# Two layer norms folded into the stages behind them, in a kernel of four chained layers

## The chip, the cores and the metric

One Trainium2 chip, all 8 of its cores; each core computes one of the 8 batch elements and the cores exchange nothing. The metric is the device time of the slowest core in microseconds (us). Most executions of a kernel agree within 0.3%. All arithmetic that matters here is float32.

## The reference, cut to what matters

Four layers are chained: a small non-local block, a 16-head attention with statistics, a decoder block (layer L2 below), and a recurrent block. The change touches L2 only, on a core's 128 tokens of width 256:

```python
def layernorm(x, scale, bias):
    m = jnp.mean(x, axis=-1, keepdims=True)
    v = jnp.mean(jnp.square(x - m), axis=-1, keepdims=True)
    return (x - m) * jax.lax.rsqrt(v + EPS) * scale + bias

ln_out = layernorm(hidden_states, ln1_s, ln1_b)
q, k, v = jnp.split(ln_out @ w_qkv + b_qkv, 3, axis=-1)
ctx = merge_heads(attention(split_heads(q), split_heads(k), split_heads(v), ltor_mask))
x = hidden_states + ctx @ w_ao + b_ao
ln_out = layernorm(x, ln2_s, ln2_b)                      # layer norm 1 of the kernel (from 0)
q = ln_out @ w_q + b_q
k, v = jnp.split(encoder_states @ w_kv + b_kv, 2, axis=-1)
ctx = merge_heads(attention(split_heads(q), split_heads(k), split_heads(v), cross_mask))
x = x + ctx @ w_co + b_co
ln_out = layernorm(x, ln3_s, ln3_b)                      # layer norm 2 of the kernel
return x + gelu(ln_out @ w1 + b1) @ w2 + b2              # w1: 256 x 1024
```

`attention` has 16 heads of width 16: scores / 4, times the mask, minus 10000 where masked, softmax, times the values.

## The kernel before

One program per engine, written out by hand in one file. The order on each engine is the order of the text, and the engines meet only through named semaphores (`then_inc`, `wait_ge`). Nothing is scheduled by a planner. All weights are loaded once by 25 DMAs that SyncE issues in the first 30 us. Every stage works on one tile of 128 tokens by 256 channels, so there is no loop over tiles to hide behind: nearly the whole kernel is one chain of dependent steps. TensorE is given filler matmuls (`keep_warm(n, bank)`, line 1015: n bf16 matmuls of zeros, 128 by 128 by 256) in the places where it would wait.

The part that the change touches, in order of time:

- Layer norm i (`ln` on VectorE, lines 764 to 776; `ln_scale` and `ln_turned` on ScalarE; `turn_ln` on TensorE): statistics of the rows (L766, L768), square root on ScalarE (L519), reciprocal (L770), the normalized rows XH (L771), two transposes on TensorE (L1209), and then the scale and shift per channel while the transposed halves LNT are written, half 0 by ScalarE (L525) and half 1 by VectorE (L775).
- Self attention `attention(0)`, then layer norm 1, then cross attention `attention(1)`. Queries from LNT (L1222); their copies into QT, masked by the parity of the head, by VectorE (L781) and ScalarE (L531); scores in four groups of heads (L1252); `masked` (L790), the fill with -10000 (`filled` L796 on VectorE, `fills` L410 on GpSimd), the maxima (L802), the exponentials on ScalarE (L542), transposes of the probabilities in four groups k (L1293), their copies by VectorE (L820), the contexts (L1270), and the 1/sum of each head brought in by a transpose (L1276) and a product (CT2, L826).
- The output projection (L1307) adds CT2 times WO onto the residual with its bias, which was put into the bank AO before (L1286). The result feeds the next layer norm and, with the next bias added, becomes the next residual (X3B, X4B).
- After layer norm 2: the residual is put into a bank (L1320), 16 matmuls with W1 (L1326) fill four banks, ScalarE applies the gelu with the bias b1 (L562), and 8 matmuls with W2 (L1332) add up. Layer norm 3, which belongs to the next layer, follows; ahead of its statistics VectorE makes two small copies (L875).

Of the kernel before, what the change touches and what calls it, by code (L numbers as in the profile page):

```python
# [8 lines left out]
F32 = mybir.dt.float32  # L9
# [20 lines left out]
G = 4  # L30
# [21 lines left out]
AO_BANK = 3  # L52
# [8 lines left out]
LATE = 10  # L61

# [25 lines left out]
def four_layers(nc, first, cols, rows, kv_mask, bits, enc, masks, wh, wo, w_ff1, w_ff2, w3, maa_w1, maa_w2, td_w1, td_w2,  # L88
                sel, gather, out):
    with ExitStack() as stack:  # L90
# [44 lines left out]
        def rv(name):  # L135
# [11 lines left out]
        cell_act = sb("cell_act", [P, 8])  # L147
        X0S = sb("X0S", [P, N])
# [27 lines left out]
        SD = sb("SD", [P, 2, 128])  # L176
        XM = sb("XM", [P, N])
# [20 lines left out]
        XH = sb("XH", [P, 5, N])  # L198
# [5 lines left out]
        V2 = sb("V2", [P, 2, H2, 2 * D2])  # L204
        SM, PT2 = (AREA[:, i * 2 * H2 * C:(i + 1) * 2 * H2 * C].rearrange("p (a h c) -> p a h c", a=2, h=H2) for i in range(2))
# [45 lines left out]
        pg_mm, pg_ready, mt_mm, mt_ready, at_mm, at_ready, th_mm, th_ready, y_mm, x1_ready = (  # L251
            sem(s) for s in ("pg_mm", "pg_ready", "mt_mm", "mt_ready", "at_mm", "at_ready", "th_mm", "th_ready", "y_mm", "x1_ready"))
        mask_ready, k_mm, kp_ready, ks_mm, ks_act = (
            sem(s) for s in ("mask_ready", "k_mm", "kp_ready", "ks_mm", "ks_act"))
        v_mm, v_ready, vsq_ready, ve_ready = sem("v_mm"), sem("v_ready"), sem("vsq_ready"), sem("ve_ready")
        q_mm, qp_ready, qs_mm, qs_act = (
            sem(s) for s in ("q_mm", "qp_ready", "qs_mm", "qs_act"))
# [103 lines left out]
        def _(pool):  # L361
# [6 lines left out]
            g.memset(V2[:, :, :, :], 0.0).then_inc(cleared, 1)  # L368

# [6 lines left out]
            g.tensor_copy(IDENT_B[:, :], IDENT[:, :]).then_inc(ident_b_ready, 1)  # L376

# [44 lines left out]
            last.then_inc(v2_ready, 1)  # L422
            pool.wait_ge(fill_ready, 1)
            fills(0)
            fills(1)
# [24 lines left out]
        def _(act):  # L450
# [10 lines left out]
            act.wait_ge(mt_mm, 1)  # L461
            s.activation(MT[:, :], PS[0:CI, 1, 0:CI], ACT.Copy, scale=1.0 / N).then_inc(mt_ready, 1)
            act.wait_ge(cols_in, 16)
            act.wait_ge(th_mm, 1)
            s.activation(TH[:, :], PS[0:CI, 2, 0:N], ACT.Identity, bias=cv("theta_b", 0, CI)).then_inc(th_ready, 1)
            act.wait_ge(at_mm, 1)
            s.activation(AT[:, :], PS[0:CI, 1, CI:CI + 128], ACT.Copy).then_inc(at_ready, 1)
# [46 lines left out]
            s.activation(VE[:, :], PS[:, 7, 0:N], ACT.Copy).then_inc(ve_ready, 1)  # L514

            def ln_scale(i):

                act.wait_ge(ln_var, i + 1)
                s.activation(VEP[:, i:i + 1], BMV[:, i, 1:2], ACT.Sqrt, bias=(eps if i < 4 else eps_of_double)[:, :]).then_inc(ln_std, 1)  # L519
# [7 lines left out]
            def attention(a):  # L527

                act.wait_ge(qe_mm, 2 * a + 2)
                for par in range(2):  # L530
                    s.activation(QT[:, a, 2 + par, :], PS[:, 5, 0:C], ACT.Identity, scale=cv("parity", par),  # L531
                                 bias=cv(("bq_self", "bq_cross")[a], 2 + par)).then_inc(qt_act, 1)
# [21 lines left out]
            ln_turned(0, ("ln1_s", "ln1_b"))  # L554
            attention(0)
            ln_turned(1, ("ln2_s", "ln2_b"))
            attention(1)
            ln_turned(2, ("ln3_s", "ln3_b"))
            s.activation(cell_act[:, 3:4], eps[:, :], ACT.Gelu_apprx_tanh)
            for o in range(FF // P):  # L560
                act.wait_ge(ff_mm, o // 2 + 1)
                s.activation(HF[:, o, :], PS[:, 4 + o // 2, (o % 2) * C:(o % 2 + 1) * C], ACT.Gelu_apprx_tanh,  # L562
                             bias=cv("b1", o)).then_inc(ff_act, 1)
# [61 lines left out]
        def _(dve):  # L625
# [6 lines left out]
            v.memset(eps_of_double[:, :], 4 * EPS)  # L632
# [241 lines left out]
            for i in range(2):  # L874
                v.tensor_copy(LNX[:, 3 + i, :, 0:1], ENC[:, :, 1 - i:2 - i])  # L875
# [120 lines left out]
        def _(pe):  # L996
# [220 lines left out]
            def attention(a):  # L1217
# [16 lines left out]
                if a == 0:  # L1234
                    of_keys(0)
# [325 lines left out]
```

## Time and profile before

| | us |
|---|---|
| median of 3 runs | 121.92 (121.42 to 122.06) |
| profiled execution, its own time | 121.76 |
| span of its slowest core (core 6) | 120.0 (cores 117.8 to 120.0) |
| TensorE busy in the span | 106.5 (89%) |
| VectorE, ScalarE, GpSimd busy | 76.2, 66.0, 24.3 |

The profile lists for every engine its instructions with start and duration. A float32 matmul shows as two records on TensorE (PE), each with a weight load (PEld) of its own; a transpose shows as one. The end of a matmul is modelled, and the records overlap, so the distance from start to start is the cost of one in a row of them. Fillers count as busy time: of TensorE's 106.5 us, 35.7 are fillers. "Idle before" in brackets is the time that the engine stood still ahead of an instruction, with what released it.

### The profile page before, as it was taken

The page shows a single profiled execution, that of the slowest core. Times are in us where ns is not written, and L with a number is a line of the kernel's source. Part 1 is how long each engine was busy: PE and PEld are TensorE (multiplying, and loading weights), DVE is VectorE, ACT ScalarE, POOL GpSimd, SP SyncE. Part 2 cuts the span into 40 slices and gives each one's busy share as a digit, 9 for nine tenths or more (in the row PEclk, how much of TensorE's full clock was granted, in tenths as well). Part 3 has the DMA queues.
Part 4 walks back from the last instruction along what each step waited for, and adds up shares of the span by engine and source line. Part 5 has one row for each costly group of instructions (what it writes and reads, how often), then busy time and mean ns, then how long its engine had stood idle before and what let it go on. Part 6 is the DMA issues. An engine that isn't in the chain of part 4 may idle for free.

```text
span 120.0 us, 2472 instructions; the slowest of 8 cores (117.8 to 120.0 us)
## 1 busy us (share of the span) xinstructions
PE 106.5 (89%) x942; PEld 74.8 (62%) x942; DVE 76.2 (64%) x206; ACT 66.0 (55%) x184; POOL 24.3 (20%) x49
## 2 busy tenths in 40 slices
PE   6959989999999797879888889899899999998790
PEld 4835635554367475545665547698677999575480
DVE  4028869988276657995659993400739599953732
ACT  2202187888865218997365987675284733231560
POOL 4001203323840502500006200000006419100000
PEclk9999999999999999999999999999999999999999
DMA  2176899999996100000000000000000000000001
GB/s 85 25 188 168 230 306 299 305 326 304 360 311 273 54 2 0 0 0 5 0 0 0 0 5 0 0 0 0 5 0 0 0 5 8 0 0 0 0 0 44
DMA packets 4094, 9.93 MB, mean 83 GB/s; under 512 B 1041, under 2 KB 2674, under 8 KB 3698
## 3 DMA queue, kind: packets, MB, share of 16 engines
q1 hardware_dynamic: 4072, 9.77, 26.1%
q8 instruction: 7, 0.11, 0.4%
q14 instruction: 5, 0.04, 0.1%
q10 hardware_dynamic: 10, 0.00, 0.0%
HBM read 9.64 MB, written 0.13 MB: 81 GB/s over the span
## 4 chain that ended last, share of the span: by engine, by line
PE 62%; DVE 17%; ACT 8%; DMA 6%; issue 3%; POOL 1%; SPq 1%; DVEq 0%; POOLq 0%; ACTq 0%
PE PS L1015 9%; DMA fst<-in_first_dram 6%; ACT AREA L542 4%; PE PS L1131 4%; PE PS L1145 4%; PE PS L1326 3%; PE PS L1373 3%; PE PS L1332 3%; DVE XH L771 2%; DVE AREA L790 2%; PE PS L1003 2%; DVE NMX L802 2%; PE PS L1270 2%; PE PS L1307 2%; PE PS L1103 2%
## 5 line engine op out<-in xcount | busy, mean ns | idle before, releaser
L1015 PE MATMUL PS<-FILLER 128*128 128x256 bf16 x246 | 35.7, 282 | 1.6 <-POOL FILLER L367 0.9
L1015 PEld LDWEIGHTS PS<-FILLER 128*128 128x128 bf16 x246 | 23.0, 101 | 9.0 <-issue 2.5
L542 ACT ACTIVATE AREA<-AREA,NMX 128x128 f32<-128x128 f32 x32 | 12.4, 390 | 1.8 <-DVE NMX L802 1.8
L689 DVE TENSOR_REDUCE NMX<-PS 128x2 f32<-128x512 f32 x16 | 10.3, 683 | 1.0 <-PE PS L1103 0.9
L497 ACT ACTIVATE AREA<-PS 128x512 f32<-128x512 f32 x16 | 9.0, 596 | 2.3 <-PE PS L1131 2.0
L410 POOL TENSOR_TENSOR AREA<-AREA,FILL 128x512 f32<-128x512 f32 x4 | 5.0, 1269 | 20.8 <-DVE AREA L790 20.8
L1293 PE MATMUL PS<-IDENT,AREA 128*128 128x128 f32 x32 | 5.2, 285 | 1.9 <-ACT AREA L542 1.8
L790 DVE SCALAR_TENSOR_TENSOR AREA<-PS,MASKS 128x512 f32<-128x512 f32 x8 | 5.5, 686 | 1.6 <-PE PS L1252 1.5
L431 POOL TENSOR_TENSOR WORK<-WORK,SX 128x256 f32<-128x256 f32 x2 | 1.4, 723 | 24.4 <-ACT WORK L578 24.4
L542 ACT ACTIVATION_READ_ACCUMULATOR AREA<-AREA,NMX 128x1 f32 x32 | 6.1, 190 | 0.0
L525 ACT ACTIVATE LNX<-PS,col 128x128 f32<-128x128 f32 x5 | 2.3, 458 | 6.6 <-PE PS L1209 6.6
L1293 PEld LDWEIGHTS PS<-IDENT,AREA 128*128 128x128 f32 x32 | 3.4, 141 | 4.0 <-ACT AREA L542 4.0
L802 DVE TENSOR_REDUCE NMX<-AREA 128x4 f32<-128x512 f32 x8 | 5.5, 684 | 0.5 <-POOL AREA L410 0.4
L1131 PE MATMUL PS<-QS,KS 64*128 64x256 bf16 x32 | 5.5, 272 | 0.2 <-ACT QS L491 0.2
L1103 PE MATMUL PS<-KS,QS 64*128 64x256 bf16 x32 | 5.0, 271 | 0.3 <-ACT QS L483 0.2
L1252 PE MATMUL PS<-KT,QT 32*128 32x128 f32 x64 | 4.0, 320 | 1.1 <-ACT QT L531 0.9
L875 DVE COPY LNX<-ENC 128x2 f32<-128x2 f32 x2 | 0.2, 168 | 7.4 <-PE PS L1332 7.4
L1145 PE MATMUL PS<-AREA,VV 128*32 128x256 f32 x64 | 4.9, 390 | 0.0
L914 DVE TENSOR_TENSOR_SCAN AREA<-WORK,PS 128x512 f32<-128x512 f32 (+1 forms) x5 | 4.8, 990 | 0.0
L1252 PEld LDWEIGHTS PS<-KT,QT 32*128 32x128 f32 x64 | 2.6, 182 | 2.7 <-issue 2.5
L471 ACT ACTIVATE KS<-PS,col 128x512 bf16<-128x512 f32 x3 | 2.0, 690 | 4.1 <-PE PS L1030 4.1
L1131 PEld LDWEIGHTS PS<-QS,KS 64*128 64x128 bf16 x32 | 1.8, 94 | 3.7 <-ACT AREA L497 1.8
(275 smaller groups left out, 225.8 us busy)
## 6 DMA issues: line engine op xcount, KB each, us to landing
W<-in_w_ff_dram SPq DMA_DIRECT2D x2, 1024.0 KB, 14.6
W<-in_w_dram SPq DMA_DIRECT2D x1, 2048.0 KB, 16.1
WH<-in_wh_dram SPq DMA_DIRECT2D x2, 768.0 KB, 13.3
SEL<-in_sel_dram SPq DMA_DIRECT2D x1, 704.0 KB, 16.7
row<-in_rows_dram SPq DMA_DIRECT2D x1, 640.0 KB, 15.5
WO<-in_wo_dram SPq DMA_DIRECT2D x1, 512.0 KB, 16.6
BITS<-in_bits_dram SPq DMA_DIRECT2D x2, 192.0 KB
fst<-in_first_dram SPq DMA_DIRECT2D x1, 256.0 KB, 2.9
```

The lines of the kernel that those rows point to most:

```text
L410: g.tensor_tensor(SM[:, a, hs, :], SM[:, a, hs, :], FILL[:, a, :].unsqueeze(1).to_broadcast([P, 4, C]), ALU.add).then_inc(sc_filled, 1)
L497: s.activation(PT[:, h, :, :], pair(3 + h % 2), ACT.Exp, scale=float(D1) ** -0.5).then_inc(t_exp, 1)
L542: last = s.activation(SM[:, a, h, :], SM[:, a, h, :], ACT.Exp, bias=NMX2[:, a, h:h + 1], accum_out=RS2[:, a, n:n + 1])
L689: v.tensor_reduce(NMX[:, :, h], pair(h % 3), AX.X, ALU.max, negate=True).then_inc(s_max, 1)
L790: v.scalar_tensor_tensor(out=SM[:, a, 4 * k:4 * k + 4, :], in0=PS[:, 4 * (k % 2):4 * (k % 2) + G, 0:C], scalar=float(D2) ** -0.5, in1=MASK ...
L802: v.tensor_reduce(NMX2[:, a, 4 * k:4 * k + 4], SM[:, a, 4 * k:4 * k + 4, :], AX.X, ALU.max, negate=True).then_inc(sc_nmax, 1)
L1015: mm(pair(bank)[:, 0, :].rearrange("p (r n) -> p r n", r=2), FILLER[:, :], FILLER[:, :].unsqueeze(1).to_broadcast([P, 2, P]), start=True, ...
L1103: last = mm(PS[:, h % 3, q * N:(q + 1) * N], QS[r:r + ROWS1, m, q * 128:(q + 1) * 128], KS[r:r + ROWS1, m, :], start=True, stop=True)
L1131: last = mm(PS[:, 3 + h % 2, k * N:(k + 1) * N], KS[r:r + ROWS1, m, k * 128:(k + 1) * 128], QS[r:r + ROWS1, m, :], start=True, stop=True)
L1145: last = mm(PS[32 * i:32 * i + 32, 6 + j % 2, (j // 2) * N:(j // 2 + 1) * N], VV[:, k, VC * h:VC * h + 32], PT[:, h, k, :], start=(k == 0) ...
L1252: last = mm(PS[:, 4 * (t % 2) + g, 0:C], QT[32 * g:32 * g + 32, a, t, :], KT[32 * g:32 * g + 32, a, t // 2, :], start=True, stop=True)
L1293: last = tr(PS[:, bank, g * C:(g + 1) * C], SM[:, a, 4 * k + g, :], IDENT[:, :])
```

## The change

Layer norms 1 and 2 are no longer applied to the rows and transposed. Instead the output projection is computed twice: once as before, for the statistics and the next residual, and once transposed and with each token's mean taken out, from a residual and an output weight whose rows have been centred (X2BC, X3BC, WOC; by GpSimd, from means that ScalarE sums). The transposed deviations get the scale of the layer norm only. The shift of the layer norm and the division by the standard deviation are applied behind the projection:

- Layer norm 1: the shift times the query weights, with the query bias, is one row LQ, made early. It is added to the queries by one more matmul for each half, times a diagonal matrix of the deviations (DIAG), so that the queries come out multiplied by the deviation; the scores are then multiplied by its reciprocal, in `masked`, in place of the constant.
- Layer norm 2: the shift times W1 is made by 16 matmuls with one moving column each, in cross attention, in the place of 8 fillers, and added to b1 (FB). One matmul spreads the reciprocal deviations over all partitions (RSDB); VectorE multiplies the W1 results by it (U), and the gelu reads U.

Ten early semaphores are merged into two counters of the same events. The residual's matmul (L1320 before) now comes behind those of W1, and the two copies of L875 ahead of the wait for W2. The fillers around the two former transposes fall away.

```diff
# GpSimd
+            g.memset(ONESF[:, :], 1.0).then_inc(cleared, 1)
...
+            pool.wait_ge(cols_in, 16)
+            step(g.tensor_tensor(BQS[:, :], col[:, o:o + 4:2], col[:, o + 1:o + 4:2], ALU.add))
+            for e in range(2):
+                last = g.tensor_scalar(DBQ[:, e, :], IDENT[:, :], BQS[:, e:e + 1], None, ALU.mult)
+            last.then_inc(dbq_ready, 1)
...
+            def residual_centred(a, to, x):
+                g.tensor_scalar(to, x[:, :], BMV[:, a, 0:1], MB[:, a:a + 1], ALU.subtract, ALU.add).then_inc(centred_ready, 1)
+            def wo_centred(a):
+                pool.wait_ge(row_means, a + 2)
+                for c in range(2):
+                    last = g.tensor_scalar(WOC[:, a, c, :], WO[:, a, c, :], WOM[:, a, c:c + 1], None, ALU.add)
+                last.then_inc(centred_ready, 1)
...
+            residual_centred(0, X2BC, X2B)
+            wo_centred(0)
             pool.wait_ge(fill_ready, 1)
             fills(0)
+            wo_centred(1)
+            pool.wait_ge(res_copied, 1)
+            g.tensor_tensor(X3B[:, :], XN[:, :], rv("b_co"), ALU.add).then_inc(res_ready, 1)
+            pool.wait_ge(res_ready, 1)
+            residual_centred(1, X3BC, X3B)
             fills(1)
# ScalarE
+            act.wait_ge(rows_b_in, 16)
+            for i, name in enumerate(("b_ao", "b_co")):
+                last = s.activation(JUNK[:, i, :], rv(name), ACT.Copy, scale=-1.0 / N, accum_out=MB[:, i:i + 1])
+            last.then_inc(row_means, 1)
...
+            def ln_folded(i, name):
+                act.wait_ge(ln_tr, i + 1)
+                s.activation(LNT[:, i, 0, :], PS[:, XT_BANK[0], 0:C], ACT.Copy, scale=cv(name)).then_inc(ln_act, 1)
+                ln_scale(i)
+                if i == 1:
+                    s.activation(XN[:, :], PS[:, AO_BANK, 0:N], ACT.Copy).then_inc(res_copied, 1)
...
             ln_turned(0, ("ln1_s", "ln1_b"))
+            act.wait_ge(folded_mm, FOLDED_MM["query_bias"])
+            s.activation(LQ[:, :], PS[:, 1, 0:N], ACT.Copy, scale=float(D2) ** -0.5).then_inc(lq_ready, 1)
+            act.wait_ge(wo_in, 16)
+            for a in range(2):
+                for c in range(2):
+                    last = s.activation(JUNK[:, 2 + 2 * a + c, :], WO[:, a, c, :], ACT.Copy, scale=-1.0 / N, accum_out=WOM[:, a, c:c + 1])
+                last.then_inc(row_means, 1)
             attention(0)
-            ln_turned(1, ("ln2_s", "ln2_b"))
+            ln_folded(1, "ln2_s")
             attention(1)
-            ln_turned(2, ("ln3_s", "ln3_b"))
+            ln_folded(2, "ln3_s")
...
-                act.wait_ge(ff_mm, o // 2 + 1)
-                s.activation(HF[:, o, :], PS[:, 4 + o // 2, (o % 2) * C:(o % 2 + 1) * C], ACT.Gelu_apprx_tanh, bias=cv("b1", o)).then_inc(ff_act, 1)
+                act.wait_ge(ff_scaled, o // 2 + 1)
+                act.wait_ge(fb_ready, 1)
+                s.activation(HF[:, o, :], U[:, o, :], ACT.Gelu_apprx_tanh, bias=FB[:, o:o + 1]).then_inc(ff_act, 1)
# VectorE
+            def ln_folded(i, x, name, scaled):
+                step(v.bn_stats(BST[:, i, :], x))
+                v.memset(cell[:, i:i + 1], 0.0)
+                v.bn_aggr(BMV[:, i, :], BST[:, i, :]).then_inc(ln_var, 1)
+                dve.wait_ge(ln_tr, i + 1)
+                v.tensor_scalar(LNT[:, i, 1, :], PS[:, XT_BANK[1], 0:C], cv(name, 1), None, ALU.mult).then_inc(ln_dve, 1)
+                dve.wait_ge(ln_std, i + 1)
+                if scaled:
+                    step(v.reciprocal(RSD[:, i:i + 1], VEP[:, i:i + 1]))
+                    v.tensor_scalar(DIAG[:, i - 1, :], IDENT[:, :], RSD[:, i:i + 1], None, ALU.mult).then_inc(ln_hat, 1)
+                else:
+                    v.tensor_scalar(DIAG[:, i - 1, :], IDENT[:, :], VEP[:, i:i + 1], None, ALU.mult).then_inc(ln_hat, 1)
+                    step(v.reciprocal(RSD[:, i:i + 1], VEP[:, i:i + 1]))
...  masked: scalar=RSD[:, 1:2] if a else float(D2) ** -0.5
                 copied(0)
+                if a == 1:
+                    dve.wait_ge(folded_mm, FOLDED_MM["ff_bias"])
+                    v.tensor_tensor(FB[:, :], PS[:, 0, N:N + FF // P], col[:, o:o + FF // P], ALU.add).then_inc(fb_ready, 1)
...
+            dve.wait_ge(folded_mm, FOLDED_MM["deviations"])
+            step(v.tensor_copy(RSDB[:, :], PS[:, 2, 0:C]))
+            for j in range(FF // N):
+                dve.wait_ge(ff_mm, j + 1)
+                v.tensor_tensor(U[:, 2 * j:2 * j + 2, :], half(4 + j, 0), RSDB[:, :].unsqueeze(1).to_broadcast([P, 2, C]), ALU.mult).then_inc(ff_scaled, 1)
+                if j == 0:
+                    v.tensor_tensor(X4B[:, :], after_attention, rv("b2"), ALU.add).then_inc(res_ready, 1)
# TensorE
+                if i == 0:      # in turn_ln
+                    for c in range(2):
+                        mm(PS[:, 1, 0:N], cv("ln2_b", c).to_broadcast([P, P]), weight(3, c), start=(c == 0), stop=False)
+                    for e in range(2):
+                        last = mm(PS[:, 1, e * P:(e + 1) * P], ONESF[:, :], DBQ[:, e, :], start=False, stop=(e == 1))
+                    last.then_inc(folded_mm, 1)
-                keep_warm((20, 14, 14, 14, 14)[i], 5)
+                keep_warm((14, 14, 14, 14, 14)[i], 5)
...
+                def query_bias(e):
+                    mm(PS[:, 4 + e, 0:C], block_of(LQ, e), DIAG[:, 0, :], start=False, stop=True).then_inc(qe_mm, 1)
...
                 pe.wait_ge(sc_masked, 4 * a + 3)
-                keep_warm((0, 8)[a], 3)
+                if a == 1:
+                    pe.wait_ge(late_in, 16 * LATE)
+                    for o in range(FF // P):
+                        for c in range(2):
+                            last = mm(PS[:, 0, N + o:N + o + 1], W1[:, c, o * P:(o + 1) * P], cv("ln3_b", c), start=(c == 0), stop=(c == 1))
+                    last.then_inc(folded_mm, 1)
...
+                pe.wait_ge(centred_ready, ...)
                 for c in range(2):
                     pe.wait_ge(ct_ready, 2 * a + c + 1)
                     last = mm(PS[:, AO_BANK, 0:N], CT2[:, a, c, :], WO[:, a, c, :], start=False, stop=(c == 1))
-                last.then_inc(ao_mm, 1)
+                    if c == 1:
+                        last.then_inc(ao_mm, 1)
+                    for e in range(2):
+                        if c == 0:
+                            mm(PS[:, XT_BANK[e], 0:C], block_of((X2BC, X3BC)[a], e), IDENT[:, :], start=True, stop=False)
+                        last = mm(PS[:, XT_BANK[e], 0:C], block_of(WOC[:, a, c, :], e), CT2[:, a, c, :], start=False, stop=(c == 1))
+                last.then_inc(ln_tr, 1)
...
-            turn_ln(1)
             attention(1)
-            turn_ln(2)
-            pe.wait_ge(res_ready, 2)
-            mm(PS[:, 0, 0:N], IDENT[:, :], X4B[:, :], start=True, stop=False)
             ln_done(2)
             for o in range(FF // P):
+                if o == 2:
+                    pe.wait_ge(ln_hat, 3)
+                    mm(PS[:, 2, 0:C], ONESF[:, :], DIAG[:, 1, :], start=True, stop=True).then_inc(folded_mm, 1)
                 ...
+            pe.wait_ge(res_ready, 2)
+            mm(PS[:, 0, 0:N], IDENT[:, :], X4B[:, :], start=True, stop=False)
```

## Rows read from the trace of the kernel before

**Rows 1.** Cores with their clock; the page's granted clock in 40 slices.

```profile
core 6: 120.0 us, clock 1.000
...
PEclk9999999999999999999999999999999999999999
```

**Rows 2.** Timeline: start, duration, engine, line, operation, idle before; 55 to 62 us.

```profile
55.81 1.25 PE L1307 MATMUL PS<-WO,CT 128*128 128x256 f32 x4
...
56.01 0.29 DVE L826 TENSOR_TENSOR CT<-PS,RBT 128x128 f32<-128x128 f32 x1 [0.62 <-PE PS L1270]
...
57.10 0.43 DVE L766 BATCH_NORM_STATS2 BST<-PS 128x6 f32<-128x256 f32 x1 [0.79 <-PE PS L1307]
57.57 0.18 DVE L768 BATCH_NORM_AGGREGATE BMV<-BST 128x2 f32<-128x6 f32 x1
...
57.78 0.29 ACT L519 ACTIVATE VEP<-BMV,eps 128x1 f32<-128x1 f32 x1 [0.49 <-DVE BMV L768]
...
59.38 0.46 ACT L525 ACTIVATE LNX<-PS,col 128x128 f32<-128x128 f32 x1 [1.31 <-PE PS L1209]
59.39 0.41 DVE L775 TENSOR_SCALAR LNX<-PS,col 128x128 f32<-128x128 f32 x1 [0.20 <-PE PS L1209]
...
59.94 1.13 PE L1222 MATMUL PS<-LNX,WH 128*128 128x128 f32 x8 [0.16 <-ACT LNX L525]
...
61.33 0.50 PE L1252 MATMUL PS<-KT,QT 32*128 32x128 f32 x8
61.90 0.69 DVE L790 SCALAR_TENSOR_TENSOR AREA<-PS,MASKS 128x512 f32<-128x512 f32 x1 [0.51 <-PE PS L1252]
```

**Rows 3.** Timeline of the end of cross attention, 65.3 to 72.6 us.

```profile
65.29 1.05 PE L1015 MATMUL PS<-FILLER 128*128 128x256 bf16 x8
...
66.37 0.66 PE L1293 MATMUL PS<-IDENT,AREA 128*128 128x128 f32 x4
...
68.58 0.68 DVE L820 COPY AREA<-PS 128x512 f32<-128x512 f32 x1
...
69.46 0.66 PE L1293 MATMUL PS<-IDENT,AREA 128*128 128x128 f32 x4 [0.45 <-ACT AREA L542]
...
69.55 1.29 DVE L820 COPY AREA<-PS 128x512 f32<-128x512 f32 x2
...
71.00 0.65 PE L1293 MATMUL PS<-IDENT,AREA 128*128 128x128 f32 x4
...
72.57 1.24 PE L1307 MATMUL PS<-WO,CT 128*128 128x256 f32 x4
```

**Rows 4.** Timeline of the two matmul runs behind layer norm 2.

```profile
76.00 0.70 PE L1320 MATMUL PS<-X4B,IDENT 128*128 128x256 f32 x2
...
76.66 3.83 PE L1326 MATMUL PS<-LNX,W 128*128 128x128 f32 x32
...
80.33 3.62 PE L1332 MATMUL PS<-W,WORK 128*128 128x256 f32 x16
...
83.99 0.24 DVE L875 COPY LNX<-ENC 128x2 f32<-128x2 f32 x2 [7.43 <-PE PS L1332]
84.13 0.43 DVE L766 BATCH_NORM_STATS2 BST<-PS 128x6 f32<-128x256 f32 x1
```

**Rows 5.** Timeline of the weight loads alone, where 16 columns move.

```profile
107.00 0.30 PEld L1392 LDWEIGHTS PS<-SEL,AREA 128*128 128x128 f32 x2
107.22 0.73 PEld L1455 LDWEIGHTS PS<-W,AREA 128*128 128x128 f32 x4
```

**Rows 6.** Timeline in self attention, then a group of the page.

```profile
43.65 0.46 ACT L531 ACTIVATE QT<-PS,col 128x128 f32<-128x128 f32 x1 [1.71 <-PE PS L1222]
...
44.89 0.37 ACT L536 ACTIVATE KT<-PS,col 128x128 f32<-128x128 f32 x1 [0.78 <-PE PS L1229]
...
47.17 2.50 POOL L410 TENSOR_TENSOR AREA<-AREA,FILL 128x512 f32<-128x512 f32 x2 [6.37 <-DVE AREA L790]
...
L542 ACT ACTIVATION_READ_ACCUMULATOR AREA<-AREA,NMX 128x1 f32 x32 | 6.1, 190 | 0.0
```

More of the change, by code:

```diff
@@ L61 @@
 LATE = 10
+FIRST_MM = {name: i + 1 for i, name in enumerate(("pg", "k", "mt", "th", "at", "y", "v", "q"))}
+FIRST_ACT = dict(mt=1, th=2, at=3)
+FOLDED_MM = dict(query_bias=1, ff_bias=2, deviations=3)
+CENTRED = dict(residual_self=1, wo_self=2, wo_cross=3, residual_cross=4)
 COLS = {}
@@ L147, in four_layers @@
         cell_act = sb("cell_act", [P, 8])
+        eps_16 = sb("eps_16", [P, 1])
+        ONESF = sb("ONESF", [P, P])
+        BQS = sb("BQS", [P, 2])
+        DBQ = sb("DBQ", [P, 2, P])
+        MB = sb("MB", [P, 2])
+        WOM = sb("WOM", [P, 2, 2])
+        RSDB = sb("RSDB", [P, C])
+        FB = sb("FB", [P, FF // P])
         X0S = sb("X0S", [P, N])
@@ L176, in four_layers @@
         SD = sb("SD", [P, 2, 128])
+        X2BC, X3BC, LQ = (x[:, :, :].rearrange("p q n -> p (q n)") for x in (MN, EX, SD))
+        DIAG = SQ
+        WOC = KS[:, :, :].rearrange("p m n -> p (m n)").bitcast(F32).rearrange("p (a c n) -> p a c n", a=2, c=2)
         XM = sb("XM", [P, N])
@@ L853, in _ @@
             dve.wait_ge(rows_b_in, 16)
[L854 to L855 removed]
+            ln_folded(1, after_attention, "ln2_s", False)
             attention(1)
[L857 to L858 removed]
+            ln_folded(2, after_attention, "ln3_s", True)
+            dve.wait_ge(folded_mm, FOLDED_MM["deviations"])
+            step(v.tensor_copy(RSDB[:, :], PS[:, 2, 0:C]))
+            for j in range(FF // N):
+                dve.wait_ge(ff_mm, j + 1)
+                v.tensor_tensor(U[:, 2 * j:2 * j + 2, :], half(4 + j, 0), RSDB[:, :].unsqueeze(1).to_broadcast([P, 2, C]),
+                                ALU.mult).then_inc(ff_scaled, 1)
+                if j == 0:
+                    v.tensor_tensor(X4B[:, :], after_attention, rv("b2"), ALU.add).then_inc(res_ready, 1)
+            dve.wait_ge(enc_in, 16)
+            for i in range(2):
+                v.tensor_copy(LNX[:, 3 + i, :, 0:1], ENC[:, :, 1 - i:2 - i])
             dve.wait_ge(ff2_mm, 1)
@@ L871, in shifted @@
                                            op0=ALU.mult, op1=ALU.add).then_inc(done, 1)
-            dve.wait_ge(enc_in, 16)
-            for i in range(2):
-                v.tensor_copy(LNX[:, 3 + i, :, 0:1], ENC[:, :, 1 - i:2 - i])
             ln(3, PS[:, 0, 0:N], ("l3ln1_s", "l3ln1_b"),
@@ L1039, in _ @@
                 last = mm(PS[:, 0, j * 128:(j + 1) * 128], CTX[:, j * 128:(j + 1) * 128], part_of("w_pg"), start=True, stop=True)
-            last.then_inc(pg_mm, 1)
-            mm(PS[:, 4, 0:N], part_of("wk"), CTX, start=True, stop=True).then_inc(k_mm, 1)
+            last.then_inc(first_mm, 1)
+            mm(PS[:, 4, 0:N], part_of("wk"), CTX, start=True, stop=True).then_inc(first_mm, 1)
             keep_warm(9, 7)
@@ L1304, in attention @@
                 pe.wait_ge(wo_in, 16)
+                pe.wait_ge(centred_ready, max(CENTRED[k] for k in (("residual_self", "wo_self"), ("residual_cross", "wo_cross"))[a]))
                 for c in range(2):
```

117 lines of the change are left out of this document (71 added, 46 removed).

## The prediction

> **What bounds the kernel now.** I read first the view of all cores: the slowest, core 6, spans 120.0 us at a full clock, as does every slice of the page [rows 1], so no difference between cores or clocks has to be explained. Next the chain of waits, to see whether an engine or a sequence is the bound: TensorE, VectorE and ScalarE take turns in it and no engine limits it for long. So I read the timeline around the two layer norms, and ask of each edit only what it does to the next instruction of the chain. Around layer norm 1 [rows 2] the reader is to see a strict relay: the product CT2 ends at 56.30, the output projection is through at 57.10 (start of the statistics), then statistics, square root, reciprocal, normalizing, transposes and scaling one after another until the query matmuls start at 59.94, and scores at 61.33. Behind layer norm 2 TensorE itself is the bound: 32 records with W1, then 16 with W2, with no gap [rows 4]. Between them, in cross attention, ScalarE's exponentials set the pace and TensorE has slack at 65.3 to 69 [rows 3].
>
> Unit prices on TensorE: 128 moving columns in float32 cost 0.11 us a record (32 in 3.83), 256 columns 0.22 (16 in 3.62) [rows 4], and what a record delivers is seen some 0.3 us (0.4 for 256 columns) after its start.
>
> **Stage 1, layer norm 1.** Before, from the first record of L1307 (55.81) to the query matmuls: 4.13 us [rows 2]. After: TensorE runs AO for c=0 (first record 0.32 with its load, second 0.22 = 0.54), then four small matmuls of 2 records (8 x 0.11 = 0.88), then AO for c=1 (0.43). It no longer waits for CT2 at 56.30, since it is busy until 57.23. The sum AO is seen by VectorE at 57.86 in place of 57.10: 0.76 us late. The last four small records end at about 58.30. Meanwhile the statistics take 57.86 to 58.50 (0.43 + 0.18 and the gaps, rows of L766 and L768). VectorE writes its half of LNT from 58.50 for 0.35 to 0.41 (L775 has one scalar more), so TensorE starts the queries at 58.95 in place of 59.94 [rows 2]: 0.99 gained. This is the transposes and the normalizing gone, less the larger block. The deviations are late next: ScalarE writes its half at 58.30 to 58.68, the square root till 58.9 (0.29), VectorE the diagonal (0.29, as the 128 x 128 product of L826) till 59.2, and TensorE wants it at 59.5, so it waits for nothing. The two bias matmuls add 4 records, 0.44. Scores start at 61.33 - 0.99 + 0.44 = 60.78, 0.55 earlier. The scores' product with a scalar from memory is not in the trace: between 0 and the 0.06 by which two such scalars exceed one in these estimates; I take 0.05 us in all, which leaves a shift of -0.5 at the exponentials. GpSimd has the new residual to make from a copy that ScalarE ends at about 59.3; at twice the 1.25 of one L410 instruction [rows 6] it is done at 61.8, ahead of its fills.
>
> **Stage 2, cross attention.** Here 8 fillers, 0.86 us in a slack that ends at 66.37, become 16 matmuls that move one column each but load 128 x 128 float32 weights each, two records apiece. What does a weight load cost that no moving data covers? The nearest rows are two loads at 107.00 with 16 moving columns, the next load at 107.22 [rows 5]: 0.11 us each. So 32 x 0.11 = 3.5 us. They begin at 65.29 - 0.5 + 0.06 = 64.85 and end at 68.35, where the transposes of group 0 stood at 66.37. From there everything is queued behind them on TensorE: group 0 is seen 0.70 later, 69.05, and VectorE's first copy starts there, 0.47 later than its 68.58 [rows 3]; without the block it would have started at 68.08. FB adds about 0.15 on VectorE. The second copy moves from 69.55 to 70.17, the third ends at 71.46 in place of 70.84 (0.62 later, of which 0.14 was slack before the last exponential). TensorE: group 0, 4 fillers, group 1 and the residual are 4 x 0.44 = 1.75 us, so group 2 starts at 70.1 in place of 69.46 and its result comes at 70.8, just as VectorE is free. Group 3 starts at 71.36 in place of 71.00. The last copy, the last contexts and L1307 follow 0.5 later: 73.07 in place of 72.57 [rows 3]. So this stage eats the 0.5 gained and 0.5 more. Bounds: nothing of it if 32 small records cost no more than the 8 fillers (shift -0.5 at L1307), and 4.8 us for the block, 0.3 for each matmul as in the 0.30 that two loads last [rows 5], which puts L1307 at +1.8.
>
> The Trainium skill (TensorE: Matmul & The Clock Gate, section LDWEIGHTS) has a weight load take its columns divided by 1.2 in ns, 107 ns for 128; the rows agree at 110. Its section Back-to-back issue gap has a matmul of 1 to 64 columns follow the last after about 25 ns when weights are left aside; by that figure the block would be 32 x 25 = 0.8 us, and the sum would be that of the first rival below. The rows speak for the load.
>
> **Stage 3, layer norm 2 and the W1 run.** From L1307 to W1 was 76.66 - 72.57 = 4.09; it becomes 3.15 (the block and the chain of stage 1 again): 0.94 gained. The W1 run gets one matmul more, 0.22, and the residual's matmul comes out of a gap (L1320 at 76.00, with W1 not yet possible) into the run: 0.43. So the W2 run starts at 0.94 - 0.65 = 0.29 less after L1307. VectorE's four products, of 0.41 each like the residual sum of the same shape, run 0.3 to 0.4 behind each pair of W1 blocks; the last gelu ends near 8.4 us after L1307, while W2 wants it at 10. TensorE stays the bound, and those products are free; ScalarE's table load for the gelu also fits (from 3.1 to 4.5 us, first input at 5.2). The two copies of L875 (0.24) leave the path: statistics start at 83.99 instead of 84.13, 0.14 gained [rows 4].
>
> **What is costed at nothing.** Early work: ScalarE gets LQ and four sums over WO between 41.9 and its QT. It idles 1.71 before QT and 0.78 before KT [rows 6], 2.49 in all, and the next scores need both; against it stand 0.3 for LQ and four times about 0.5 (an exponential with its sum goes out each 0.39, its read alone is 190 ns, and these rows are twice as wide): 2.3. If that cover were gone by 0.3, the first attention would start 0.3 later. GpSimd idles 6.37 before its fills [rows 6], for some 3.5 us of new work. TensorE's 1.3 us of bias rows (4 records of 0.22, 4 of 0.11) take the place of 6 fillers (0.66) while it waits for layer norm 0; if that wait did not cover the difference, 0.65 would be lost. SyncE and the DMAs change nothing.
>
> **Sum.** -0.55 + 0.05 (stage 1), +1.0 (stage 2, from -0.5 to +0.5), -0.29 and -0.14 (stage 3): +0.07. Against the profiled execution's 121.76 (1.76 outside its span) that is 121.8; that execution lies 0.16 below the median 121.92 of the runs. I predict 121.8, no change. About 0.5% (0.6 us) is what a measurement of this kernel can tell from none.
>
> **Rivals.**
> 1. The column matmuls are cheap. If a load hides behind its predecessor they last about what the fillers did, and the whole shift of -0.5 reaches L1307: 121.76 - 0.5 - 0.29 - 0.14 = 120.8. For it: the row count alone, and that the work moved is tiny. Against it: [rows 5]. A part of it would also come if the queue behind were absorbed by the exponentials.
> 2. The clock falls (slower). The clock is granted in full in all 40 slices [rows 1], with fillers in nearly every gap. The block of stage 2 is 3.5 us in which the array multiplies 16 columns in all, where 8 fillers of 256 columns stood. If the chip takes this as idle, TensorE comes out of it at 1.2 GHz, half of its 2.4. What follows until L1307 holds about 2.2 us of its records on the path (5 groups of 0.44), which double, and the block at L1307 with 1.9 more, most of it on the path: +2.2 to +4, more if W1 (3.83) is caught too. I put it at 121.8 + 2.6 = 124.4. It decides from the point where the clock is below 1.00 for 2 us behind 68.3, on any core, as the slowest one counts. Against it: loads may keep the array busy enough. The Trainium skill (same page, section What's actually happening) says that the clock is halved when the array has been idle and released by activity; the trace of before, with its fillers, shows only the full level.
> 3. The hidden pieces show: ScalarE's sums in self attention come out 0.3 us over their gap, the diagonal is late, products with memory scalars cost 0.06 each. Together about 0.8: 122.6. For it: several covers have 0.2 us to spare. Against it: each is worked out as fitting.
>
> **How the numbers follow.** Forecast 57%, with its own range 121.1 to 122.5 (the row of each unit price good to 10% over a 3.5 us block gives 0.35, as much again for the queue behind); rival 1 20%, rival 2 13%, rival 3 10%. Faster by over 0.5%: rival 1 (0.20) and 0.08 of the forecast. Slower: rival 2 (0.13), most of rival 3 (0.07), and 0.07 of the forecast. Within: the other 0.45. The range takes in most of rival 1 and of rival 3 and stops short of rival 2: 120.6 to 123.2.
>
> **What would show it.** Right: queries of cross attention about 0.5 earlier against L1307's end of self attention, 32 weight loads 0.11 apart, group 0's transposes about 2 us later relative to their exponentials, L1307 of cross attention 0.5 later, W1 to W2 4.3 us instead of 3.67. Wrong: loads 0.03 apart, a clock slice below full, VectorE's statistics behind L1307 less than 0.7 later, or a gelu for which W2 waits.

## The result and the profile after

The changed kernel takes 125.86 us (median of 4 runs, 124.47 to 126.86) against 121.86 of the kernel before beside it: a ratio of 1.029, 95% interval 1.025 to 1.033. It is slower by 4.0 us by the medians and 3.5 by the ratio, where 121.8 and no change were forecast. A few executions of any of these kernels run in a slower state, with a lower clock on some cores; the medians count them, the ratios and the counts of cores below do not. The profiled execution took 125.53 us, 3.77 more than that of the kernel before. Four lines of its page and two of the view of all cores show where to look first:

```profile
span 123.6 us, 2563 instructions; the slowest of 8 cores (120.9 to 123.6 us)
PEclk9999999999999999999998559999999999999999
...
L1387 PEld LDWEIGHTS PS<-col,W 128*128 128x128 f32 x32 | 5.5, 273 | 0.3 <-DVE AREA L882 0.3
L1387 PE MATMUL PS<-col,W 128*128 128x1 f32 x32 | 5.6, 310 | 0.1
```

```profile
core 1: 120.9 us, clock 0.986
...
core 7: 123.6 us, clock 0.972
```

Before, every slice had the full clock [rows 1], and so had seven of the eight cores; the eighth, core 7, had 0.997, as its clock fell at 118.5 us, 2 us behind TensorE's last record. Now two slices stand at half and the one ahead of them at 0.8, and every core's mean clock is below 0.99, here and in the other executions. The slices lie in cross attention, at or behind the 16 column matmuls of L1387 (32 records, as each float32 matmul is two).

Next the timeline of core 7, cut to the records that answer to [rows 2 to 4] (start and duration in us; in brackets the idle time before, and what ended it):

```profile
56.24 0.70 PE L1438 MATMUL PS<-WO,CT 128*128 128x256 f32 x2
57.67 0.60 PE L1438 MATMUL PS<-WO,CT 128*128 128x256 f32 x2
58.31 0.43 DVE L854 BATCH_NORM_STATS2 BST<-PS 128x6 f32<-128x256 f32 x1 [1.56 <-PE PS L1438]
59.34 0.68 PE L1333 MATMUL PS<-LNX,WH 128*128 128x128 f32 x4 [0.19 <-DVE LNX L858]
61.74 0.75 DVE L882 SCALAR_TENSOR_TENSOR AREA<-PS,RSD,MASKS 128x512 f32<-128x512 f32 x1 [0.78 <-PE PS L1375]
64.64 0.40 ACT L608 ACTIVATE AREA<-AREA,NMX 128x128 f32<-128x128 f32 x1 [1.54 <-DVE NMX L895]
65.31 5.54 PEld L1387 LDWEIGHTS PS<-col,W 128*128 128x128 f32 x32 [0.29 <-DVE AREA L882]
70.59 0.90 PEld L1421 LDWEIGHTS PS<-IDENT,AREA 128*128 128x128 f32 x4
70.80 1.09 PE L1421 MATMUL PS<-IDENT,AREA 128*128 128x128 f32 x4
71.94 0.69 DVE L913 COPY AREA<-PS 128x512 f32<-128x512 f32 x1 [3.29 <-PE PS L1421]
76.79 0.70 PE L1438 MATMUL PS<-WO,CT 128*128 128x256 f32 x2
79.84 1.13 PE L1458 MATMUL PS<-LNX,W 128*128 128x128 f32 x8 [0.47 <-ACT LNX L579]
83.71 0.60 PE L1463 MATMUL PS<-X4B,IDENT 128*128 128x256 f32 x2
84.14 3.62 PE L1466 MATMUL PS<-W,WORK 128*128 128x256 f32 x16
87.80 0.43 DVE L840 BATCH_NORM_STATS2 BST<-PS 128x6 f32<-128x256 f32 x1 [3.32 <-PE PS L1466]
```

The reader is to see three things. The layer norms became short, as the change means. The block of 32 loads lasts 5.54 us. Behind it VectorE stands idle for 3.29 us ahead of its first copy L913, and four transposes take 1.09 us where [rows 3] has 0.66. The view of stretches says why (length, then busy time of each engine with its instructions, then the granted clock, 1.00 being 2.4 GHz and 0.50 being 1.2):

```profile
core 7: us, PE busy (x) PEld busy (x) DVE busy (x) ACT busy (x) POOL busy (x), PEclk, DMA share, GB/s
61.00:65.00 4.00, 3.26 (x45) 2.07 (x42) 3.19 (x5) 2.43 (x6) 1.62 (x2) 1.00 0.00 0
65.00:67.00 2.00, 1.91 (x23) 1.71 (x19) 1.87 (x4) 2.00 (x13) 1.61 (x2) 0.96 0.00 0
67.00:69.00 2.00, 2.00 (x11) 2.00 (x11) 1.61 (x3) 2.00 (x12) 0.00 (x0) 0.50 0.03 8
69.00:71.00 2.00, 2.00 (x11) 2.00 (x11) 0.00 (x0) 1.90 (x10) 0.00 (x0) 0.50 0.00 0
71.00:73.00 2.00, 2.00 (x11) 1.75 (x11) 1.03 (x4) 0.00 (x0) 0.00 (x0) 0.50 0.00 0
73.00:75.00 2.00, 2.00 (x25) 1.60 (x23) 1.16 (x3) 0.00 (x0) 0.00 (x0) 0.83 0.00 0
75.00:77.00 2.00, 2.00 (x31) 1.19 (x24) 1.31 (x6) 1.19 (x4) 0.00 (x0) 1.00 0.00 0
```

From 67 to 71 us TensorE and its weight loads are busy for 2.00 us of 2.00 and yet the clock is at its lower level, with 11 records in 2 us. By the 0.96 of the stretch from 65 to 67 it fell at 66.8, 1.5 us after the block's start and inside it; it came back behind 73, some 6.8 us later. On core 1 all 32 loads ran at the full clock, in 3.65 us; it fell at the block's end and stayed down for 3.4 us. So the same program has several lengths:

| stage, us | before | after |
|---|---|---|
| A: output projection of self attention (L1307, after: L1438) to the first exponential of cross attention | 8.86 | 8.39 |
| B: that exponential to the output projection of cross attention | 7.90 | 12.09 to 12.18; core 1: 10.55 |
| C: from there to the copy that VectorE makes behind layer norm 3's statistics (X5D; L877, after: L980) | 13.23 | 12.68 |

The starts are those of the timelines of all 8 cores; where one value stands, they agree to 0.02 us or so. What lies between layer norm 0's statistics and A takes 16.66 to 16.69 us before and 16.68 to 16.70 after. Ahead of these statistics the cores of one execution differ by 2 us (they start at 36.97 to 39.13 before, at 37.48 to 39.56 after), so a few tenths there would not be seen. A and C gain 0.47 + 0.55, B loses 4.2 to 4.3 on seven cores: 3.2 us in the sum. Core 7 also reached L1438 of self attention at 56.24, 0.43 later than core 6 before, all of it ahead of layer norm 0's statistics: with that, the slowest span is 3.6 longer (123.6 against 120.0).

### The profile page after: what moved, and what is told of

It is laid out like the page before. It is cut to its first block, busy times and chain, and to the rows that moved or that the text cites. A ratio compares the mean times of both kernels' runs of the same rounds, so it can differ in the third digit from the quotient of the medians.

```text
span 123.6 us, 2563 instructions; the slowest of 8 cores (120.9 to 123.6 us)
## 1 busy us (share of the span) xinstructions
PE 111.5 (90%) x966; PEld 82.1 (66%) x966; DVE 77.2 (62%) x212; ACT 68.6 (55%) x198; POOL 33.2 (27%) x60
## 4 chain that ended last, share of the span: by engine, by line
PE 68%; DVE 17%; DMA 5%; ACT 4%; issue 3%; POOL 1%; DVEq 0%; ACTq 0%; POOLq 0%
PE PS L1118 10%; DMA row<-in_rows_dram 5%; PE PS L1387 5%; PE PS L1234 4%; PE PS L1248 4%; PE PS L1458 3%; PE PS L1507 3%; DVE AREA L882 3%; PE PS L1466 3%; PE PS L1421 3%; PE PS L1106 2%; DVE NMX L895 2%; PE PS L1398 2%; PE PS L1206 2%; PE PS L1333 2%
## 5 line engine op out<-in xcount | busy, mean ns | idle before, releaser
L1118 PE MATMUL PS<-FILLER 128*128 128x256 bf16 x204 | 31.1, 287 | 1.9 <-POOL FILLER L386 0.9
L1118 PEld LDWEIGHTS PS<-FILLER 128*128 128x128 bf16 x204 | 19.2, 103 | 8.5 <-issue 2.3
L608 ACT ACTIVATE AREA<-AREA,NMX 128x128 f32<-128x128 f32 x32 | 12.3, 387 | 2.1 <-DVE NMX L895 2.1
L1421 PE MATMUL PS<-IDENT,AREA 128*128 128x128 f32 x32 | 5.9, 316 | 0.9 <-ACT AREA L608 0.9
L913 DVE COPY AREA<-PS 128x512 f32<-128x512 f32 x6 | 4.0, 686 | 4.1 <-PE PS L1421 4.1
L1421 PEld LDWEIGHTS PS<-IDENT,AREA 128*128 128x128 f32 x32 | 4.5, 167 | 2.1 <-ACT AREA L608 1.9
L1387 PEld LDWEIGHTS PS<-col,W 128*128 128x128 f32 x32 | 5.5, 273 | 0.3 <-DVE AREA L882 0.3
L1387 PE MATMUL PS<-col,W 128*128 128x1 f32 x32 | 5.6, 310 | 0.1
L1458 PE MATMUL PS<-LNX,W 128*128 128x128 f32 x32 | 4.0, 277 | 0.5 <-ACT LNX L579 0.5
```

What stands on the lines that cost most here:

```text
L608: last = s.activation(SM[:, a, h, :], SM[:, a, h, :], ACT.Exp, bias=NMX2[:, a, h:h + 1], accum_out=RS2[:, a, n:n + 1])
L1118: mm(pair(bank)[:, 0, :].rearrange("p (r n) -> p r n", r=2), FILLER[:, :], FILLER[:, :].unsqueeze(1).to_broadcast([P, 2, P]), start=True, ...
L1387: last = mm(PS[:, 0, N + o:N + o + 1], W1[:, c, o * P:(o + 1) * P], cv("ln3_b", c), start=(c == 0), stop=(c == 1))
L1421: last = tr(PS[:, bank, g * C:(g + 1) * C], SM[:, a, 4 * k + g, :], IDENT[:, :])
L1458: last = mm(PS[:, 4 + o // 2, (o % 2) * C:(o % 2 + 1) * C], W1[:, c, o * P:(o + 1) * P], LNT[:, 2, c, :], start=(c == 0), stop=(c == 1))
```

## The experiments

The theory: a block of 32 float32 weight loads that moves one column at a time makes the chip grant TensorE half its clock (T1). The rivals: the queue behind a block of 3.5 us costs it all by itself (T2); the fillers' absence in the gap costs it (T3); something else of the change, such as the longer hold of ScalarE, VectorE and GpSimd, does (T4). Stages A, B and C are named as above. All kernels but a_shiftout and b_fill32 compute the whole result; these two leave the shift of layer norm 2 out (FB is a copy of b1).

### The block taken out, its queue kept, its columns widened

**a_shiftout**: the 8 fillers in the block's place, all else changed.

```diff
-                    for o in range(FF // P):
-                        for c in range(2):
-                            last = mm(PS[:, 0, N + o:N + o + 1], W1[:, c, o * P:(o + 1) * P], cv("ln3_b", c), ...)
+                    for o in range(8):
+                        last = mm(..., FILLER[:, :], FILLER[:, :].unsqueeze(1).to_broadcast([P, 2, P]), ...)
```

> The changed kernel with the 16 one-column matmuls left out and the 8 fillers of the kernel before in their place; the shift of the last layer norm is left out of the result. Theory 1 (these matmuls alone made the change slow, all else gains): the clock is full in every slice, cross attention takes what it took before, and the gains of 0.47 us at the first exponential and 0.54 us from the output projection to the next layer norm remain: about 1.0 us less than the kernel before, 120.8. Theory 2 (the other new work, on GpSimd and ScalarE, is at fault): the time stays near 125, or above 122.5.

Measured: 121.08 us (8 runs), ratio 0.995 (0.992 to 0.998). All slices full, A 8.39, B 7.90 (to 7.92), C 12.68 on all cores. The whole loss lies with the block, so T4 falls. The time is 0.8 us below the kernel before, where the stages give 1.02; what the difference is was not followed.

**b_fill32**: as above, with `range(32)`: as many bf16 matmuls of 256 columns of zeros as the block has loads.

> The changed kernel with 32 bf16 fillers of 256 moving columns in the place of the 16 one-column matmuls (32 weight loads), so that TensorE is occupied for the same 3.5 us at a full clock but moves columns all the while; the shift of the last layer norm is left out. Theory 1 (the clock fell because hardly a column moved; the queue behind the block costs 1.0 us besides): full clock, the stage from the first exponential to the output projection of cross attention 8.9 us (7.9 before, 12.2 changed), total about 121.8. Rival (TensorE's occupation as such costs the time, with or without the clock): over 11 us for that stage and a total near 125.

Measured: 121.89 us (11 runs), ratio 1.000 (0.998 to 1.001). B is 8.75 to 8.76 on all cores. Core 3's timeline has 3.50 us from the run of fillers to the transposes behind it, as long as the block was forecast:

```profile
64.95 3.67 PE L1386 MATMUL PS<-FILLER 128*128 128x256 bf16 x32
68.45 0.60 PE L1421 MATMUL PS<-IDENT,AREA 128*128 128x128 f32 x4
...
73.02 0.70 PE L1438 MATMUL PS<-WO,CT 128*128 128x256 f32 x2
```

A queue of 3.5 us costs stage B 0.86, not 4.2: T2 is worth a fifth of it. (In the profiled execution, of 125.71 us, core 4 stood at half clock from 10 to 17 us, far ahead of the block, behind a wait of 1.56 us for a DMA; no core did in the other ten executions.)

**d_wide**: the block stands where it was, with the same weights and the same 32 loads, but each matmul moves its column 128 times. One of the equal results is read.

```diff
-  last = mm(PS[:, 0, N + o:N + o + 1], W1[:, c, o * P:(o + 1) * P], cv("ln3_b", c), ...)
+  last = mm(PS[:, 2 * (o // 4), (o % 4) * C:(o % 4 + 1) * C], W1[:, c, o * P:(o + 1) * P], cv("ln3_b", c).to_broadcast([P, C]), ...)
```

> The changed kernel with the same 16 matmuls, each moving the shift 128 times over (128 equal columns in place of 1, of which the first is used); the result is complete and the 32 weight loads are the same. Theory 1: a load sets the pace of 0.11 us per record either way, so the block takes 3.5 us, but the array is busy, the clock stays full, and the time is what the prediction summed: 121.8 or a little less. Rival (loads or their number bring the clock down): half clock for 6.8 us again and near 126.

Measured: 121.80 us (10 runs), ratio 0.999 (0.997 to 1.002). Its page has a full clock in every slice. A stretch of core 3 inside the block, then its loads in the view of groups (busy time of the group, mean ns of one, idle before):

```profile
67.00:69.00 2.00, 2.00 (x21) 2.00 (x20) 1.27 (x2) 2.00 (x12) 0.00 (x0) 1.00 0.03 8
```

```profile
L1389 PEld LDWEIGHTS PS<-col,W 128*128 128x128 f32 x32 | 3.6, 191 | 0.3 <-DVE AREA L882 0.3
```

The engines are as busy as in the changed kernel, by the records, the clock is full, and the 32 loads take what core 1 needed for them at the full clock, with 128 times the columns. The timeline of its core 3 is close to the one that the prediction worked out for the change, with 3.67 us from the block to the transposes where 3.5 was forecast:

```profile
64.96 3.84 PE L1389 MATMUL PS<-col,W 128*128 128x128 f32 x32
68.63 0.60 PE L1424 MATMUL PS<-IDENT,AREA 128*128 128x128 f32 x4
...
73.20 0.70 PE L1441 MATMUL PS<-WO,CT 128*128 128x256 f32 x2
```

B is 8.92 to 8.93 on all cores: the queue behind the block costs 1.02. The rest of stage B's loss, 12.15 - 8.92 = 3.2, goes with one thing only, that one column was moved where 128 are now. In no execution was a core's mean clock below 0.99. This speaks for T1 and against T3 as the whole of it, as the fillers are absent here as well.

### The block alone, and the fillers alone

**g_before_block**: the kernel before, with the block in place of the 8 fillers, its results unused. **h_before_idle**: the kernel before with those fillers simply gone.

```diff
-                keep_warm((0, 8)[a], 3)
+                if a == 1:        # g_before_block; nothing in h_before_idle
+                    ...
+                    for o in range(FF // P):
+                        for c in range(2):
+                            mm(PS[:, 0, N + o:N + o + 1], W1[:, c, o * P:(o + 1) * P], cv("ln3_b", c), ...)
```

> The kernel before with only the 16 one-column matmuls in the place of its 8 fillers of cross attention; nobody reads what they write, so the result is complete. Theory 1 (the block alone is the cause): the clock falls to half in all cores for 3.4 to 6.8 us behind 65, the stage from the first exponential to the output projection goes from 7.9 to about 12 us, the total is near 126. Rival (the block does it only together with the other changes, such as the fillers taken away at the layer norms): full clock and about 122.9.

Measured: 125.5 us (4 runs), ratio 1.027 (1.022 to 1.031). The clock falls on all 8 cores; B is 12.02 to 12.12 on five and 10.47 to 10.49 on three, A and C as before. A stretch of core 4:

```profile
67.00:69.00 2.00, 2.00 (x11) 2.00 (x11) 1.15 (x2) 2.00 (x11) 0.00 (x0) 0.50 0.00 0
```

Nothing else of the change is in this kernel, so the block in the fillers' place does it alone.

> The kernel before without the 8 fillers of cross attention and with nothing in their place. TensorE idles 1.1 us there. If a lack of moving columns over 1 us were enough the clock would fall and the time exceed 123; theory 1 says that it takes the 3.5 us of the block, so here the clock stays full and the time is 121.9, no change.

Measured: 122.16 us (10 runs), ratio 1.000 (0.996 to 1.004). The time came out as expected, the full clock did not. The time hides something that the view of cores and the timeline of core 2 show:

```profile
core 1: 119.2 us, clock 0.986
core 2: 120.0 us, clock 0.986
core 3: 119.8 us, clock 1.000
core 4: 120.0 us, clock 0.986
```

```profile
66.09 0.79 PE L1292 MATMUL PS<-IDENT,AREA 128*128 128x128 f32 x4 [1.21 <-ACT AREA L542]
66.67 1.06 PE L1015 MATMUL PS<-FILLER 128*128 128x256 bf16 x4
67.54 1.11 PE L1292 MATMUL PS<-IDENT,AREA 128*128 128x128 f32 x4
```

Behind an idle time of 1.21 us, which all cores have, the clock falls on three of the eight: four transposes take 1.11 us where 0.66 is their time at the full clock, and B is 8.62, 8.09 and 8.58 there in place of 7.90. Over the executions it is 15 cores of 56, with one to four in each. The fillers had been doing work for the clock. T3 is thus part of the truth: the fillers' absence alone brings the clock down on some cores, and with the block of single columns in their place it falls on all. That it costs so little here because the slow stretch meets slack and no queue of 3.5 us is argued from the stages, not shown.

### How the block can be kept

**c_mixed**: one filler behind each of the first seven pairs of column matmuls. **k_block32**: the contiguous block with 32 equal columns.

```diff
+                        if o < FF // P - 1:         # c_mixed
+                            keep_warm(1, 3)
...
-  last = mm(PS[:, 0, N + o:N + o + 1], ..., cv("ln3_b", c), ...)
+  last = mm(PS[:, 0, N + 32 * o:N + 32 * o + 32], ..., cv("ln3_b", c).to_broadcast([P, 32]), ...)   # k_block32
```

> The changed kernel with one bf16 filler of 256 columns behind each of the first seven pairs of one-column matmuls; the result is complete. If some moving columns among the loads are enough, the clock stays full, the block takes 3.5 + 7 x 0.11 = 4.3 us, the queue behind it ends 0.8 us later than with the bare block at a full clock, and the total is about 122.5. If the loads themselves (and not the lack of columns) bring the clock down, it falls as before and the total is near 126.

> The changed kernel with the 16 matmuls in one block as the change has them, each moving 32 equal columns in place of 1; the result is complete. If 32 columns are enough in one block, it is as the block with 128 columns: full clock, 8.92 us from the first exponential to the output projection, 121.8. If the clock falls, 32 columns at 0.11 us per record are too few for a block of 3.5 us though they mostly served in pieces, with 10.5 to 12.2 us for that stage and 124 to 126.

Measured: c_mixed 125.62 us (4 runs), 1.031 (1.026 to 1.036), with the clock down on all cores and B at 10.7 on four of them and 12.3 on the others; k_block32 125.04 us (2 runs only), 1.027 (1.022 to 1.031), down on all cores of the profiled execution, B 10.5 on three and 12.1 on five; in the other execution two cores kept the full clock. Neither seven fillers between the loads nor 32 columns in place of one save the block. The timeline of c_mixed, core 5, shows the moment: the same four records take 0.50 and then 0.75 and 0.85.

```profile
67.72 0.50 PE L1387 MATMUL PS<-col,W 128*128 128x1 f32 x4
68.09 0.27 PE L1118 MATMUL PS<-FILLER 128*128 128x256 bf16 x1
68.20 0.75 PE L1387 MATMUL PS<-col,W 128*128 128x1 f32 x4
68.81 0.37 PE L1118 MATMUL PS<-FILLER 128*128 128x256 bf16 x1
68.97 0.85 PE L1387 MATMUL PS<-col,W 128*128 128x1 f32 x4
69.69 1.09 PE L1423 MATMUL PS<-IDENT,AREA 128*128 128x128 f32 x4
```

**e_spread1** and **f_spread32**: the 16 matmuls cut into pieces of 4 and 2 that stand in gaps of self attention (4, 2) and cross attention (4, 4, 2), in place of the fillers there; one column in e, 32 equal ones in f.

```diff
+            def shift_part(a, slot):
+                n = {(0, 1): 4, (0, 2): 2, (1, 0): 4, (1, 1): 4, (1, 2): 2}.get((a, slot), 0)
+                for i in range(shift_at[0], shift_at[0] + n):
+                    o, c = i // 2, i % 2
+                    last = mm(PS[...], W1[:, c, o * P:(o + 1) * P], cv("ln3_b", c).to_broadcast([P, 1]), ...)   # 32 in f
...
-                        keep_warm(4, AO_BANK)
+                        shift_part(a, 1)
```

> The changed kernel with its 16 one-column matmuls cut up and put into the gaps in which TensorE waits for exponentials: 4 and 2 in self attention (ahead of the transposes of groups 1 and 2), 4, 4 and 2 in cross attention (ahead of groups 0, 1 and 2), in the place of the fillers there; the result is complete. The queue theory: each piece fits its gap, so the 1.0 us of queueing goes. The clock theory leaves two outcomes: if short pieces between transposes leave the clock full, 120.9 as without the block; if the missing fillers count for more than the concentration, half clock for 3.4 or 6.8 us and 123 to 125.

> As the run with the cut-up block, but every matmul moves 32 equal columns in place of 1, at the same 0.11 us per record. If the columns moved are what keeps the clock, this one has the better chance of 120.9 with a full clock in all cores; if it does no better than the one with single columns, the number of columns between 1 and 32 makes no difference.

Measured: e_spread1 123.61 us (6 runs), 1.011 (1.005 to 1.017), in the profiled execution with the clock down on all cores and B 10.35 to 10.44 on seven, 8.99 on core 6; f_spread32 121.46 us (10 runs), 0.994 (0.990 to 0.998), in the profiled execution with the clock full on seven cores, B 7.90, and half for a stretch on core 6 alone, B 9.05. Over the executions the clock fell on 20 cores of 24 in e and on 11 of 80 in f, there on changing cores. Cutting up removes the queue whole, as B is 7.90 wherever the clock is full; between e and f the columns are all that differs, and with 32 the clock falls far more rarely.

**i_spread64**: pieces of 2 and one of 4 over seven gaps, 64 equal columns, and 2 to 5 fillers kept in four of them.

```diff
-                n = {(0, 1): 4, (0, 2): 2, (1, 0): 4, (1, 1): 4, (1, 2): 2}.get((a, slot), 0)
+                n = {(0, 't'): 2, (0, 1): 4, (0, 2): 2, (1, 't'): 2, (1, 0): 2, (1, 1): 2, (1, 2): 2}.get((a, slot), 0)
...
-                        keep_warm(0, AO_BANK)
+                        keep_warm((0, 4)[a], AO_BANK)
```

> The changed kernel with the 16 matmuls cut up over seven gaps of both attentions in pieces of 2 or 4, each moving 64 equal columns, and with 2 to 5 fillers left in most of these gaps; the result is complete. Theory 1 (moving columns keep the clock, pieces in the gaps cost no queue): full clock on all cores, 7.90 us from the first exponential to the output projection as in the kernel before, about 120.9, ratio 0.992. If the one core of the 32-column version that fell to half for 3.4 us was chance and not lack of columns, this one will show such a core as well.

Measured: 120.97 us (6 runs, 120.68 to 121.15), ratio 0.993 (0.990 to 0.996): 0.9 us below the kernel before, with the complete result. A 8.39, B 7.90 to 7.94, C 12.68, and no core with a mean clock below 0.99 in any of the six executions. Core 5, a stretch and part of the timeline (columns as above):

```profile
67.00:69.00 2.00, 2.00 (x18) 1.64 (x17) 1.97 (x4) 2.00 (x11) 0.00 (x0) 1.00 0.00 0
```

```profile
66.75 0.62 PE L1339 MATMUL PS<-col,W 128*128 128x64 f32 x4
67.21 0.60 PE L1120 MATMUL PS<-FILLER 128*128 128x256 bf16 x4
```

The pieces stand between transposes in the time in which the exponentials set the pace, and none of them delays B. Which of its three edits (smaller pieces, 64 columns, fillers kept) did away with the last falls was not told apart.

## Why the prediction was wrong, step by step

**The step that failed** is the choice among the cases: the block of 32 one-column loads was taken to run at the full clock, and the fall of the clock had 13%. It happened on all 8 cores. The prediction had seen the mechanism and its place but took "loads may keep the array busy enough" for the likelier side, with no row of either kind: no stretch of the trace of before that it read held many loads and few columns, and none in which TensorE worked stood below the full clock. (That the trace of before shows only the full level is not quite so: core 7's clock fell at its very end, behind TensorE's last record.) d_wide and g_before_block show it from both sides: the same loads with 128 columns keep the clock and give the forecast 121.80, and the block alone takes the kernel before to 1.027. Rival 2's price was also low by 1.1 us (124.4 against 125.53 of the profiled execution). It let the clock fall behind 68.3, with the block at its 3.5 us; on core 7 it fell at 66.8, and the block itself became 5.54 us, 1.9 of it the clock's beside core 1's 3.65. Of its bounds for the stage, +2.2 to +4, the 3.2 measured lies in the middle, and it took 2.6; another 0.43 came from a slowest core that starts later, and 0.1 from outside the span.

The Trainium skill (TensorE: Matmul & The Clock Gate, section What's actually happening) has the clock halved when the array has been idle. Here the view of stretches shows the records of matmuls and of weight loads busy for 2.00 of 2.00 us at 0.50. The two agree only if "idle" is said of the array that multiplies and not of the queue that has work; no run measures the array itself, and the busy tenths in the page of the profile don't tell.

**Stage 1** (A): -0.5 forecast at the exponentials, -0.47 measured. The gain stands at 0.59 when the scores start (0.55 forecast). Of its terms, the statistics start 2.07 us after the first record of the projection in place of 1.29 (0.78, forecast 0.76), and VectorE's product of the scores takes 0.75 us with a scalar from memory where it took 0.69 with a constant, the upper end of the 0 to 0.06 given. Two of these products lie ahead of the first exponential, 0.12 in all where 0.05 was taken.

**Stage 2** (B): the price of a load at the full clock was right. Core 1 runs all 32 in 3.65 us, 0.11 each, and not 0.03, which the prediction named as a sign of being wrong. Starts are 213 ns apart where the clock is down (six loads of core 7 from 67.75). The queue behind was right as well: d_wide gives 1.02 where 1.0 was forecast. What failed in this stage is the clock alone, 3.2 us.

**Stage 3** (C): from L1438 to the first record with W1 are 3.05 us in place of 4.09 (3.15 forecast); from there to W2 4.30 in place of 3.67, the +0.63 being the spread of the deviations (L1456) and the residual (L1463) in the run, forecast at 4.3; from W2 to the statistics 3.66 in place of 3.80, the two copies' 0.14. No gelu was waited for. In the sum -0.55 against -0.43, the difference being the first of the three.

**What was costed at nothing** came out at nothing as far as the timelines tell: from layer norm 0's statistics to A, where the sums, LQ and the first attention lie, the changed kernel takes 16.68 to 16.70 us against 16.66 to 16.69; with the block out (a_shiftout), stage B is 7.90, that of before. What lies ahead of these statistics can't be read so closely. Rival 3 fell: of its pieces only the scalars from memory showed. Rival 1 fell with the price of a load.

**Sum**: -0.47 + 1.02 - 0.55 = 0.0 against the forecast +0.07, as d_wide shows, and 3.2 for the clock on top; with 0.43 from the later start and 0.1 outside the span that makes 3.8, where the profiled executions differ by 3.77.

## What to carry to other kernels

A float32 matmul that moves few columns costs its weight load, and here 128 columns are nearly free beside it (3.67 us from the block's first matmul to the transposes in d_wide, 3.60 with one column on core 1 of the changed kernel, at the full clock): so where the clock matters, move equal copies of the column and read one of the results. A block of small matmuls that takes the place of fillers has to be judged by what the fillers did for the clock, and the clock is to be looked at on every core, since h_before_idle's time didn't change with a half clock on three of the eight. A block of 3.5 us ahead of these transposes costs 1.0 us for the queue alone; the same work in pieces between them costs nothing.

## What the runs showed of the hardware

The granted clock falls at other moments on each core of the same program, and the stage then takes one of two lengths, about 10.5 or 12.1 us; nothing between them was seen with the block in one piece and one or 32 columns. On the longer ones the clock is at half for 6.8 us, on the shorter for 3.4 (mean clock 0.972 and 0.986). A float32 weight load of 128 columns starts every 0.11 us at the full clock and every 0.21 at half.

How often the clock fell in the middle of the kernel, told by a core's mean clock below 0.99 (a fall behind TensorE's last record leaves 0.995 or more), in cores over all executions counted:

| what stands in the place of the fillers | cores with the fall |
|---|---|
| the fillers (a_shiftout; none either in before) | 0 of 64 |
| block, 1 column (after, g_before_block; c_mixed with seven fillers) | 80 of 80 |
| block, 32 columns (k_block32) | 14 of 16 |
| block, 128 columns (d_wide) | 0 of 80 |
| pieces, 1 column (e_spread1) | 20 of 24 |
| pieces, 32 columns (f_spread32) | 11 of 80 |
| pieces, 64 columns, some fillers (i_spread64) | 0 of 48 |
| nothing (h_before_idle) | 15 of 56 |

What the chip counts is not settled, and that these rows are one rule was not shown.
